# Six-sublayer decoder on eight cores: GpSimd's split tiles held at three places, the adapter's choice made in the first layer

## The chip, the cores and the metric

The kernel runs on the 8 cores of one Trainium2 chip. Each core computes one of the 8 sequences of the batch from its own copy of the inputs, and no core waits for another. The metric is the device time in microseconds of the slowest core. TensorE is the matrix engine (PE in the profile), VectorE is DVE, ScalarE is ACT, GpSimd is POOL, and SyncE (SP) issues all transfers. On-chip data lie in SBUF; the matrix engine writes to PSUM banks.

## The reference

The input `x` has 8 sequences of 128 rows and 512 columns, all in fp32. Two layers of three sublayers are added to it:

```python
x = x + L0_attn(layernorm(x))                 # 32 heads of 128, 8 key heads, weights as 4-bit codes and scales
x = x + L0_xattn(layernorm(x), ctx, mask)     # 32 heads of 128, position bias, padding mask, RMS norm in front
x = x + L0_ffn(layernorm(x))                  # softmax over 8 experts, two kept, low-rank expert products
x = x + L1_attn(layernorm(x))                 # 32 heads of 16, 8 key heads, causal, rotated
x = x + L1_xattn(layernorm(x), ctx)           # 32 heads of 128, 8 key heads, biases
x = x + L1_ffn(layernorm(x))                  # dense product and bias, plus one of three adapters
# layernorm: (x - mean) / sqrt(var + eps).  In L1_ffn, per sequence b:
seg = searchsorted(lora_start_indices, b, side='right') - 1
adapter = clip(seg - 1, 0, 2)                 # used only where seg > 0
```

## The kernel before

The text calls the first sublayer SELFATT, the second CROSS0 (the second layer of the kernel's own count), then come moe, NARROW, CROSS1 and ffn. All weights are cut into 77 blocks of 128 x 2048 fp32 (1 MB), four tiles of 128 x 512 each. `block_order` lists them in the order in which TensorE uses them; the 20 blocks of SELFATT are codes that VectorE dequantizes, all others are split for an exact product: a high part in fp32r and the rest, the low part. ScalarE makes the high part in halves of a block (`high`, L255). The low part, raw minus high, is made in part by GpSimd, tile by tile (`low_gpsimd`, L265), and in part by VectorE (`low_vector`, L273). `pool_tiles(n)` says how many of the four tiles of block n GpSimd makes: 0 or 1 in CROSS0, 2 behind it; VectorE makes the rest of each half. There are five raw and five split slots. A load of block n waits until the low parts of block n - 5 are made; a split of block n waits until TensorE has used block n - 5. `split_end(task)` says up to which block an engine may go when it calls `low` or `high` at a task.

Each engine runs its own list in order, with waits on counting semaphores written out by hand. GpSimd's list is short: the tiles of `low`, the sum of the two rotated halves into `q_tok` and `k_tok` (`add_rotated`), for each normalization the power -0.5 of the variance that makes `factor` (`norm`, L1553), and two bias additions. In CROSS0 a tile with a `pool_window` waits for the masked scores of its step (`scores_biased`).

The blocks around the change are numbered 49 (`CROSS0 o5`), 50 (`CROSS1 k0`), 51 and 52 (`CROSS0 o6`, `o7`), 53 (`moe a`), 54 (`CROSS1 k1`), 55 (`moe b`), 56 (`NARROW q`), 57 (`CROSS1 v0`), 58 (`NARROW o`), 59 to 62 (first blocks of `steps(CROSS1)`: q0, q1, v1, q2). GpSimd calls `low` up to block 56 in the loop over CROSS0 steps, then `norm("moe")`, then `low` up to 57, 58 and 59, then `norm(NARROW)`, then block 60, then `add_rotated` for the NARROW queries, then 61 and 62.

The last CROSS0 step is done in two halves of two heads. Its probabilities go: scores on TensorE, mask and row maximum on VectorE (L1287, L1290), exponentials on ScalarE (L982), sum inverted and multiplied on VectorE (`normalize`, L1295 to L1306), turned on TensorE between the high and the low products of block 51, copied by ScalarE (L973), attention product (L781), block 52's product, `add_y` (L1182). Then the normalization for moe: VectorE writes the centered rows in two halves (L1189, `centered_ready`), TensorE turns them, ScalarE and VectorE make xT, VectorE makes the variance, GpSimd its power, and VectorE waits for it (`factor_ready`). The gate's product, a chain of small VectorE operations that picks two experts (L1446 to L1464) and `hidden` (L1466) follow, then block 55's product and the NARROW normalization of the same form. `rotate_narrow` (L1257, L1262) needs its `factor`.

`choose_adapter` is four VectorE operations on 4 numbers a row (L1386 to L1390). They compare the batch number with the start indices, which SP loads in the group `rows`, each row broadcast to 128 partitions.

Of the kernel before, what the change touches and what calls it, by code (L numbers as in the profile page):

```python
# [108 lines left out]
def pool_tiles(n):  # L109

    layer, kind, i = ORDER[n]
    if n in CODE_NUMBER:
        return 0
    if layer == CROSS0:
        return int(kind == "o" or (kind == "v" and i != 1) or (kind, i) in (("k", 0), ("k", 1)))
    return 2
# [74 lines left out]
class WeightStream:  # L191


    def __init__(self, nc, ctx, dram):
        self.dram = dram
        self.raw = ctx.enter_context(nc.sbuf_tensor("weights_raw", [128, RAW_SLOTS, BLOCK], F32))
        self.split = ctx.enter_context(nc.sbuf_tensor("weights_split", [128, SPLIT_SLOTS, 2, BLOCK], F32R))
        self.loaded = [[ctx.enter_context(nc.semaphore(f"block_loaded{i}_{half}")) for half in range(2)]
                       for i in range(RAW_SLOTS)]

        def sem(name):
            return ctx.enter_context(nc.semaphore(name))
        self.dequantized = sem("tile_dequantized")
        self.high_done = sem("half_block_high")
        self.pool_low = sem("tile_low_gpsimd")
        self.dve_low = sem("block_low_vector")
        self.used = sem("block_used")
        self.scores_biased = sem("scores_masked")
        self.next = {"load": 0, "high": 0, "pool": 0, "dve": 0}

# [47 lines left out]
    def low_gpsimd(self, pool, end, hold=0):  # L258

        for unit in self._take("pool", POOL_LOW_BEFORE[end] - hold):  # L260
            n, t = POOL_TILES[unit]
            if pool_window(n) is not None:
                pool.wait_ge(self.scores_biased, pool_window(n) + 1)
            pool.wait_ge(self.high_done, 2 * SPLIT_BEFORE[n] + 1 + t // 2)
            pool.tensor_tensor(self.split_tiles(n, LO, t, t + 1), self.raw_tiles(n, t, t + 1),  # L265
                               as_f32(self.split_tiles(n, HI, t, t + 1)), ALU.subtract).then_inc(self.pool_low, 1)
# [31 lines left out]
def decoder(nc, a, out):  # L298
    with ExitStack() as ctx:
# [143 lines left out]
        head_bias_loaded = [sem(f"head_bias_loaded{i}") for i in range(3)]  # L443
        stats_step, centered_ready, norm_turned = sem("norm_step"), sem("centered_ready"), sem("norm_turned")
        half_set = sem("half_set")
# [15 lines left out]
        scored, biased, maxed, exped = sem("scored"), stream.scores_biased, sem("row_max"), sem("exped")  # L461
        inverted, probs_ready = sem("sum_inverted"), sem("probs_ready")
        probs_turned, probsT_ready, attended = sem("probs_turned"), sem("probsT_ready"), sem("attended")
# [82 lines left out]
        for task in [t for t in tasks if t[0] == SELFATT and t[1] in "kq"] + [(NARROW, "q", 0)]:  # L546
# [6 lines left out]
                  (bias_q, "bias_q"), (bias_k, "bias_k"), (up_w, "ffn_up"), (batch_number, "batch_number")]  # L553
        rows = [(bias_o, "bias_o"), (bias_ffn, "bias_ffn"), (starts_i, "starts")]

        @block.sync
        def _(sp):
# [22 lines left out]
            for to, name in tables:  # L580
                sp.dma_start(to[:], a[name]).then_inc(tables_loaded, 16)
            load(2 * RAW_SLOTS + 2)
            sp.dma_start(masked_scores[:], a["contextT"]).then_inc(context_loaded, 16)
# [562 lines left out]
        def _(dve):  # L1146
# [36 lines left out]

            def norm(number, between=nothing, before_low=nothing):

# [41 lines left out]
                if not low_first:  # L1227
                    low_parts()
                dve.wait_ge(factor_ready, number + 1)
                if rms:  # L1230
# [104 lines left out]
            def cross_attention_step(layer, s):  # L1335
# [37 lines left out]
                if (CROSS1, "v", 1) in step_blocks(layer, s):  # L1373
                    low((CROSS1, "v", 1))
                if 2 <= s <= STEPS:
                    low((layer, "o", s - 2))
# [6 lines left out]
            def choose_adapter():  # L1383

                dve.wait_ge(rows_loaded, 16 * len(rows))
                chain(dve.tensor_copy(starts_f[:], starts_i[:]), adapter_step)  # L1386
# [30 lines left out]
            for s in range(STEPS + 2):  # L1417
                self_attention_step(s)
                if s == 3:
                    scales_low(1)  # L1420
                if s == 4:
                    dve.wait_ge(tables_loaded, 16 * len(tables))
                    dve.tensor_scalar(pad_add[:], mask_bytes[:], 1.0, -MASKED, ALU.subtract, ALU.mult)
                    dve.tensor_reduce(row_any[:], mask_bytes[:], AX.X, ALU.max).then_inc(mask_ready, 1)
                    dve.tensor_scalar(bias_q_scaled[:], bias_q[:], HD ** -0.5, None, ALU.mult)
            last_o = (SELFATT, "o", STEPS - 1)
            values_of_step(0)
# [7 lines left out]
            for s in range(STEPS + 1):  # L1435
                cross_attention_step(CROSS0, s)
                if s == 3:
                    choose_adapter()
            last_o = (CROSS0, "o", STEPS - 1)
# [32 lines left out]
            add_y(("moe", "b", 0))  # L1472
            norm(NORM_OF[NARROW])

            low(("moe", "b", 0), hold=2)
            dve.wait_ge(used, NUMBER[NARROW, "q", 0] + 1)
# [257 lines left out]
```

## Time and profile before

| what | us |
|---|---|
| median of 3 runs | 418.29 |
| lowest and highest run | 416.68, 420.77 |
| the profiled execution | 419.1 |
| its span on the slowest core (core 4) | 417.6 |
| spans of the eight cores | 406.9 to 417.6 |
| busy in the span: TensorE, VectorE, ScalarE, GpSimd | 374.8, 293.6, 239.6, 116.8 |

The time of an execution is a little more than the span, which runs from the first to the last instruction. All times of rows are microseconds from the start of the span on core 4. A timeline row gives start, duration, engine, line, operation and tiles; several operations in a row on one line are merged (x2, x8), and the bracket says how long the engine had been idle before and which work ended the idle time. TensorE's granted clock (PEclk) is 1.0 at 2.4 GHz and 0.5 at 1.2 GHz. Operations of TensorE overlap their neighbours, so starts are the better measure there.

### The profile page before, as it was taken

The numbers are of one execution on the slowest core, as the hardware profiler recorded it, in microseconds if no ns is written. First come the engines' busy times: TensorE is split into PE (matmuls) and PEld (weight loads), VectorE is DVE, ScalarE is ACT, GpSimd is POOL, SyncE is SP. The second block draws the span as 40 slices with busy tenths as digits, with TensorE's granted clock in tenths as the row PEclk, the third lists the DMA queues.
The fourth block names the chain that finished last, engine by engine and source line by source line (L and its number), as shares of the span: only waits on it lengthen the run. The fifth ranks groups of instructions, "written<-read, shape, count | busy, mean of one in ns | idle before, by whom it ended". The sixth has DMA issues, their size and how long they took to land.

```text
span 417.6 us, 6376 instructions; the slowest of 8 cores (406.9 to 417.6 us)
## 1 busy us (share of the span) xinstructions
PE 374.8 (90%) x1681; PEld 269.3 (64%) x1681; DVE 293.6 (70%) x441; ACT 239.6 (57%) x541; POOL 116.8 (28%) x96
## 2 busy tenths in 40 slices
PE   1899999999998688899899998687899989999996
PEld 1345555555565467688688886565668666777864
DVE  1488666777647768989858878675796357888733
ACT  4013444444664677878768878356384367888630
POOL 0012111111311110222020245853720086674501
PEclk9899999999999869999989999898999999999999
DMA  7999999998877999999999985993348037891000
GB/s 151 263 284 262 287 249 241 293 298 230 236 220 203 273 339 272 266 345 266 275 323 325 291 202 157 287 322 102 114 67 286 2 97 261 246 265 41 0 2 25
DMA packets 28754, 90.49 MB, mean 217 GB/s; under 512 B 4352, under 2 KB 5120, under 8 KB 28720
## 3 DMA queue, kind: packets, MB, share of 16 engines
q1 hardware_dynamic: 28720, 90.09, 74.4%
q8 instruction: 15, 0.25, 0.2%
q14 instruction: 19, 0.16, 0.1%
HBM read 89.81 MB, written 0.26 MB: 216 GB/s over the span
## 4 chain that ended last, share of the span: by engine, by line
PE 60%; DMA 14%; DVE 12%; issue 7%; ACT 4%; SPq 1%; DVEq 0%; POOL 0%; ACTq 0%; POOLq 0%
PE y_bank L173 8%; PE proj_bank L157 8%; DMA weights_raw<-weights_q 7%; PE proj_bank L173 7%; PE y_bank L157 6%; PE proj_bank L162 4%; PE score_bank L767 4%; DVE weights_split L273 4%; DMA weights_raw<-weights_o 3%; PE turn_bank L625 3%; PE y_bank L162 3%; PE outT_bank L789 3%; DMA weights_raw<-weights_v 3%; PE probsT_bank L625 3%; ACT weights_split L255 2%
## 5 line engine op out<-in xcount | busy, mean ns | idle before, releaser
L255 ACT ACTIVATE weights_split<-weights_raw 128x1024 fp32r<-128x1024 f32 x114 | 116.3, 1053 | 33.9 <-DMA weights_raw<-weights_v 13.1
L265 POOL TENSOR_TENSOR weights_split<-weights_raw,weights_split 128x512 fp32r<-128x512 f32 x67 | 94.6, 1435 | 144.0 <-DVE masked_scores L1287 84.1
L273 DVE TENSOR_TENSOR weights_split<-weights_raw,weights_split 128x1024 fp32r<-128x1024 f32 (+1 forms) x89 | 115.6, 1335 | 8.9 <-ACT weights_split L255 7.2
L173 PE MATMUL y_bank<-weights_raw,v_step 128*128 128x512 f32 x88 | 45.9, 610 | 0.0
L157 PE MATMUL proj_bank<-weights_split,xT 128*128 128x512 f32 x144 | 40.1, 423 | 4.6 <-ACT xT L952 3.4
L157 PE MATMUL proj_bank<-weights_split,contextT 128*128 128x512 f32 x160 | 41.8, 403 | 1.6 <-DVE v_step L1381 1.6
L157 PE MATMUL y_bank<-weights_split,outT 128*128 128x512 f32 x144 | 37.7, 404 | 0.6 <-ACT outT L991 0.4
L157 PEld LDWEIGHTS proj_bank<-weights_split,contextT 128*128 128x128 f32 x160 | 29.3, 188 | 9.4 <-issue 3.3
L157 PEld LDWEIGHTS proj_bank<-weights_split,xT 128*128 128x128 f32 x144 | 27.4, 200 | 10.7 <-issue 5.6
L982 ACT ACTIVATE probs<-score_bank,neg_max 128x128 f32<-128x128 f32 x74 | 26.2, 367 | 14.0 <-DVE neg_max L1290 13.9
L157 PEld LDWEIGHTS y_bank<-weights_split,outT 128*128 128x128 f32 x144 | 27.3, 192 | 8.3 <-issue 1.9
L173 PE MATMUL proj_bank<-weights_raw,v_step 128*128 128x512 f32 x64 | 31.2, 592 | 0.0
L1542 POOL TENSOR_TENSOR q_tok<-direct,crossed 128x512 f32<-128x512 f32 x9 | 11.5, 1275 | 65.5 <-DVE crossed L1248 65.1
L973 ACT ACTIVATE probsT<-probsT_bank 128x512 f32<-128x512 f32 (+1 forms) x24 | 13.8, 575 | 24.4 <-PE probsT_bank L625 24.4
L1290 DVE TENSOR_REDUCE neg_max<-score_bank 128x4 f32<-128x512 f32 (+1 forms) x19 | 12.8, 675 | 21.0 <-PE score_bank L767 19.3
L620 PE MATMUL proj_bank<-scales,row_choice 128*128 128x512 f32 x27 | 18.4, 681 | 9.5 <-DVE scales L1406 8.5
L173 PEld LDWEIGHTS y_bank<-weights_raw,v_step 128*128 128x128 f32 x88 | 16.3, 194 | 10.5 <-issue 8.9
L1169 DVE SCALAR_TENSOR_TENSOR weights_raw<-weights_raw,proj_bank 128x512 f32<-128x512 int32 x27 | 18.4, 681 | 5.9 <-DMA weights_raw<-weights_q 3.1
L162 PE MATMUL proj_bank<-weights_split,contextT 128*128 128x512 f32 x80 | 22.3, 400 | 0.0
L162 PE MATMUL y_bank<-weights_split,outT 128*128 128x512 f32 x72 | 21.7, 424 | 0.0
L625 PEld LDWEIGHTS probsT_bank<-ident,probs 128*128 128x128 f32 x104 | 12.2, 142 | 14.4 <-issue 13.5
L620 PE MATMUL turn_bank<-scales,row_choice 128*128 128x512 f32 x27 | 20.9, 773 | 0.0
(222 smaller groups left out, 645.0 us busy)
## 6 DMA issues: line engine op xcount, KB each, us to landing
weights_raw<-weights_q SPq DMA_DIRECT2D x50, 512.0 KB, 10.2
weights_raw<-weights_o SPq DMA_DIRECT2D x50, 512.0 KB, 9.4
weights_raw<-weights_k SPq DMA_DIRECT2D x24, 512.0 KB, 11.5
weights_raw<-weights_v SPq DMA_DIRECT2D x24, 512.0 KB, 9.8
head_mask<-in_position_bias SPq DMA_DIRECT2D x8, 256.0 KB, 9.6
head_mask<-in_scales SPq DMA_DIRECT2D x6, 256.0 KB, 11.0
kT_step<-in_scales SPq DMA_DIRECT2D x4, 256.0 KB, 10.1
weights_raw<-weights_moe_a SPq DMA_DIRECT2D x2, 512.0 KB, 9.1
```

The source lines that it names most:

```text
L157: pe.matmul(out, stationary(HI, kt), moving(part, kt), start=first and kt == 0 and part == HI, stop=False, skip_group_check=True)
L162: done = pe.matmul(out, stationary(LO, kt), moving(HI, kt), start=False, stop=last and kt == KT - 1, skip_group_check=True)
L173: done = pe.matmul(out, stationary(kt), moving(kt), start=first and kt == 0, stop=last and kt == KT - 1, skip_group_check=True)
L255: act.activation(self.split_tiles(n, HI, half * h, half * (h + 1)), self.raw_tiles(n, half * h, half * (h + 1)), ACT.Copy).then_inc(self.h ...
L265: pool.tensor_tensor(self.split_tiles(n, LO, t, t + 1), self.raw_tiles(n, t, t + 1), as_f32(self.split_tiles(n, HI, t, t + 1)), ALU.subtra ...
L273: dve.tensor_tensor(self.split_tiles(n, LO, a, z), self.raw_tiles(n, a, z), as_f32(self.split_tiles(n, HI, a, z)), ALU.subtract).then_inc( ...
L620: pe.matmul(bcast_bank(r), row_choice[:, row:row + 1].broadcast_to([128, 128]), scales[:, r // SCALE_ROWS, :], start=True, stop=True).then ...
L625: last = pe.transpose(bank[:, h * 128:(h + 1) * 128], tok[:, h * 128:(h + 1) * 128], ident[:])
L767: last = pe.matmul(bank[:, h * 128:(h + 1) * 128], qT[:, h, :], keys, start=not masks, stop=True, skip_group_check=True)
L973: act.activation(probsT[:, cols_of(heads)], turned_probs(layer, s, part)[0][:, cols_of(heads)], ACT.Copy)\
L982: last = act.activation(probs_slot(layer, s)[:, h * S:(h + 1) * S], src[:, h * S:(h + 1) * S], ACT.Exp, bias=neg_max[:, slot(layer, s), h: ...
L1169: dve.scalar_tensor_tensor(raw, raw.bitcast(I32), 8.0, row, ALU.subtract, ALU.mult)\
```

## The change

1. `pool_tiles` gives GpSimd no tile of blocks 51 and 52; VectorE makes their whole low part.
2. GpSimd waits at three more places: in front of block 53's tiles until all of CROSS0's probabilities are normalized (`probs_ready` at 17), in front of block 54's until both halves of moe's centered rows are written (`centered_ready` at 6), in front of block 57's until those of NARROW are (`centered_ready` at 8).
3. In step 7 of CROSS0 VectorE leaves out `low((CROSS0, "o", 5))`; block 54's low half is so made in step 8, behind the last normalization of probabilities.
4. In the NARROW normalization VectorE makes the low half of block 58 in front of its wait for `factor` instead of behind it.
5. `choose_adapter` moves from CROSS0's step 3 to SELFATT's step 4, and the transfer of the start indices from the group `rows` to the end of the group `tables`.

```diff
@@ pool_tiles
     if layer == CROSS0:
-        return int(kind == "o" or (kind == "v" and i != 1) or (kind, i) in (("k", 0), ("k", 1)))
+        return int((kind == "o" and i < STEPS - 2) or (kind == "v" and i != 1) or (kind, i) in (("k", 0), ("k", 1)))
@@ low_gpsimd
                 pool.wait_ge(self.scores_biased, pool_window(n) + 1)
+            for task, semaphore, count in ((("moe", "a", 0), self.probs_ready, 2 * STEPS + 1),
+                                           ((CROSS1, "k", 1), self.centered_ready, 2 * NORM_OF["moe"] + 2),
+                                           ((CROSS1, "v", 0), self.centered_ready, 2 * NORM_OF[NARROW] + 2)):
+                if n == NUMBER[task] and t == 0:
+                    pool.wait_ge(semaphore, count)
             pool.wait_ge(self.high_done, 2 * SPLIT_BEFORE[n] + 1 + t // 2)
@@ SP
-        rows = [(bias_o, "bias_o"), (bias_ffn, "bias_ffn"), (starts_i, "starts")]
+        rows = [(bias_o, "bias_o"), (bias_ffn, "bias_ffn")]
...
                 sp.dma_start(to[:], a[name]).then_inc(tables_loaded, 16)
+            sp.dma_start(starts_i[:], a["starts"].partition_broadcast(128)).then_inc(tables_loaded, 16)
@@ norm on VectorE
+                before_factor()
                 dve.wait_ge(factor_ready, number + 1)
@@ cross_attention_step
-                if 2 <= s <= STEPS:
+                if 2 <= s <= STEPS and (layer, s) != (CROSS0, STEPS - 1):
                     low((layer, "o", s - 2))
@@ choose_adapter
-                dve.wait_ge(rows_loaded, 16 * len(rows))
+                dve.wait_ge(numbers_set, 2)
@@ SELFATT, s == 4
-                    dve.wait_ge(tables_loaded, 16 * len(tables))
+                    dve.wait_ge(tables_loaded, 16 * (len(tables) + 1))
...
                     dve.tensor_scalar(bias_q_scaled[:], bias_q[:], HD ** -0.5, None, ALU.mult)
+                    choose_adapter()
@@ CROSS0 loop
                 cross_attention_step(CROSS0, s)
-                if s == 3:
-                    choose_adapter()
@@ behind add_y(("moe", "b", 0))
-            norm(NORM_OF[NARROW])
-
-            low(("moe", "b", 0), hold=2)
+            norm(NORM_OF[NARROW], before_factor=lambda: low(("moe", "b", 0), hold=2))
```

## Rows read from the trace of the kernel before

**Rows 1.** The page: its first line, and one row of its DMA issues.

```profile
span 417.6 us, 6376 instructions; the slowest of 8 cores (406.9 to 417.6 us)
...
weights_raw<-weights_q SPq DMA_DIRECT2D x50, 512.0 KB, 10.2
```

**Rows 2.** Chain of waits, 235 to 340 us: start, us, what.

```profile
257.21 1.94 DVE weights_split L273
...
263.06 1.38 DVE probs L1306
```

**Rows 3.** Timeline of VectorE: start, us, engine, line, operation, out<-in, count, [idle before].

```profile
246.28 2.92 DVE L273 TENSOR_TENSOR weights_split<-weights_raw,weights_split 128x512 fp32r<-128x512 f32 x2
...
260.43 1.37 DVE L1306 TENSOR_TENSOR probs<-probs,inv_sum 128x256 f32<-128x256 f32 x1
...
399.61 0.42 DVE L1306 TENSOR_TENSOR probs<-probs,inv_sum 128x256 f32<-128x256 f32 x1
```

**Rows 4.** Timeline of GpSimd, 255 to 298 us.

```profile
255.53 12.24 POOL L265 TENSOR_TENSOR weights_split<-weights_raw,weights_split 128x512 fp32r<-128x512 f32 x8 [7.41 <-DVE masked_scores L1287]
...
275.22 0.55 POOL L1553 TENSOR_TENSOR factor<-var_eps,minus_half 128x1 f32<-128x1 f32 x1 [1.91 <-DVE var_eps L1221]
276.05 2.54 POOL L265 TENSOR_TENSOR weights_split<-weights_raw,weights_split 128x512 fp32r<-128x512 f32 x2 [0.28 <-ACT weights_split L255]
...
293.88 0.55 POOL L1553 TENSOR_TENSOR factor<-var_eps,minus_half 128x1 f32<-128x1 f32 x1 [3.00 <-DVE var_eps L1221]
294.40 3.53 POOL L265 TENSOR_TENSOR weights_split<-weights_raw,weights_split 128x512 fp32r<-128x512 f32 x2
```

**Rows 5.** Timeline of TensorE, 257 to 286 us.

```profile
257.81 2.03 PE L157 MATMUL y_bank<-weights_split,outT 128*128 128x512 f32 x8
...
268.40 2.10 PE L157 MATMUL y_bank<-weights_split,outT 128*128 128x512 f32 x8 [0.18 <-ACT outT L991]
...
284.36 0.79 PE L625 MATMUL turn_bank<-ident,direct 128*128 128x128 f32 x4 [2.17 <-DVE direct L1466]
```

**Rows 6.** Timeline of VectorE from `add_y` through the routing, 272 to 284 us.

```profile
272.09 0.68 DVE L1182 SCALAR_TENSOR_TENSOR x_stream<-y_bank,x_stream 128x512 f32<-128x512 f32 x1
...
272.89 1.04 DVE L1189 SCALAR_TENSOR_TENSOR centered<-row_sum,x_stream 128x256 f32<-128x256 f32 x2
...
276.62 0.17 DVE L1446 TENSOR_REDUCE neg_top<-probsT_bank 128x1 f32<-128x8 f32 x1 [0.58 <-PE probsT_bank L162]
276.89 0.47 DVE L1447 TENSOR_TENSOR neg_top<-neg_top,factor 128x1 f32<-128x1 f32 x1
...
280.93 1.14 DVE L1461 TENSOR_SCALAR share<-key,best_key,best 128x8 f32<-128x8 f32 x1
282.17 1.11 DVE L1464 TENSOR_TENSOR shares<-share 128x8 f32<-128x8 f32 x1
```

**Rows 7.** Timeline of VectorE through the NARROW normalization, 290 to 297 us.

```profile
290.22 0.69 DVE L1182 SCALAR_TENSOR_TENSOR x_stream<-y_bank,x_stream 128x512 f32<-128x512 f32 x1 [2.45 <-PE y_bank L162]
...
291.03 0.76 DVE L1189 SCALAR_TENSOR_TENSOR centered<-row_sum,x_stream 128x256 f32<-128x256 f32 x2
...
294.60 2.17 DVE L273 TENSOR_TENSOR weights_split<-weights_raw,weights_split 128x1024 fp32r<-128x1024 f32 x1 [0.86 <-POOL factor L1553]
296.69 0.74 DVE L1257 SCALAR_TENSOR_TENSOR direct<-proj_bank,factor,cos 128x512 f32<-128x512 f32 x1
```

**Rows 8.** Timeline of TensorE around the NARROW turns, 300 to 302 us.

```profile
300.03 0.30 PE L903 MATMUL turn_bank<-ident,k_tok 128*128 128x128 f32 x1 [1.08 <-DVE k_tok L1482]
...
300.54 1.18 PE L162 MATMUL proj_bank<-weights_split,contextT 128*128 128x512 f32 x4
```

**Rows 9.** A stretch: its us; busy PE, PEld, DVE, ACT, POOL; PEclk, DMA, GB/s.

```profile
286.00:287.00 1.00, 0.80 (x2) 0.74 (x3) 1.00 (x2) 0.90 (x4) 0.00 (x0) 0.50 0.00 0
```

**Rows 10.** Timeline of VectorE in the first layer, and the adapter's first operation.

```profile
94.34 0.69 DVE L1290 TENSOR_REDUCE neg_max<-score_bank 128x4 f32<-128x512 f32 x1 [2.59 <-PE score_bank L767]
...
200.15 0.16 DVE L1386 CAST starts_f<-starts_i 128x4 f32<-128x4 int32 x1
```

More of the change, by code:

```diff
@@ L208, in __init__ @@
         self.scores_biased = sem("scores_masked")
+        self.probs_ready, self.centered_ready = sem("probs_ready"), sem("centered_ready")
         self.next = {"load": 0, "high": 0, "pool": 0, "dve": 0}
@@ L443, in decoder @@
         head_bias_loaded = [sem(f"head_bias_loaded{i}") for i in range(3)]
-        stats_step, centered_ready, norm_turned = sem("norm_step"), sem("centered_ready"), sem("norm_turned")
+        stats_step, centered_ready, norm_turned = sem("norm_step"), stream.centered_ready, sem("norm_turned")
         half_set = sem("half_set")
@@ L461, in decoder @@
         scored, biased, maxed, exped = sem("scored"), stream.scores_biased, sem("row_max"), sem("exped")
-        inverted, probs_ready = sem("sum_inverted"), sem("probs_ready")
+        inverted, probs_ready = sem("sum_inverted"), stream.probs_ready
         probs_turned, probsT_ready, attended = sem("probs_turned"), sem("probsT_ready"), sem("attended")
@@ L1182, in add_y, with norm @@
                 chain(dve.scalar_tensor_tensor(x[:], y_bank, 1.0, x[:], ALU.mult, ALU.add, accum_out=row_sum[:]), stats_step)
-            def norm(number, between=nothing, before_low=nothing):
+            def norm(number, between=nothing, before_low=nothing, before_factor=nothing):
                 for half in range(2) if number != NORM_OF[SELFATT] else ():
```

## The prediction

> **What bounds the kernel now.** I read the page first: the span is 417.6 us on the slowest core [rows 1], the profiled execution took 419.1 us and the median of the runs is 418.29. So 1.5 us lie outside the span, and this execution stands 0.8 us above the median; the sum below is made in its span and its difference is put on the median. Next I read the chain of waits between 235 and 340 us, the stretch that the change touches. There VectorE stands on the chain between the second layer's last exponentials and its last output product, with operations that are longer than their size [rows 2]: 1.38 us for 256 columns, where the same line takes 0.42 us in the later layer [rows 3]. Then the timeline of GpSimd: in just that stretch it runs eight low tiles in one go, 255.53 to 267.77 us [rows 4], where two tiles that nothing disturbs take 2.54, so 1.27 each. The timelines of TensorE and VectorE give the distances from one hand-over to the next [rows 3, 5 to 8]. Behind 344 us the chain is nearly all TensorE, so a shift that arrives there reaches the end.
>
> **What the three holds let through.** GpSimd works its list in order. The run of eight tiles is that of blocks 51 and 52 (one each), 53, 54 and 55; two more are block 56; then comes the power that makes `factor` (L1553, at 275.22). The loop over CROSS0 steps asks for all tiles up to block 56 before `norm("moe")`, and the calls up to `(CROSS1, "k", 1)` ask for 57, 58 and 59 before `norm(NARROW)`. So the hold at block 54 puts six tiles (54, 55, 56) between the centered rows and the first power, and the hold at block 57 puts six (57, 58, 59) between the next centered rows and the second power. Before, these tiles were done while the powers' inputs were not there yet. That is the argument of this forecast: the holds remove a contention, and put a queue in front of a value that VectorE waits for.
>
> **Blocks 51 and 52 to VectorE.** One more 128x512 piece each. That of block 51 is made in the step-6 group at 246.28 [rows 3], behind which the keys and the probabilities wait. A 512-column operation alone takes 0.68 [rows 6], and 2.92 for one piece of 512 and one of 1024 columns beside GpSimd (merged in one row) makes 0.97 of it: 0.6 to 1.0, taken 0.6, all on the path. The piece of block 52 ends in idle time before the next scores: nothing, 0.6 if that idle is gone.
>
> **The last probabilities.** `low` behind step 7 (1.94 us at 257.21 [rows 2]) moves behind the normalization, and GpSimd stands still until it is through. VectorE starts it at 259.1 at the latest, as now, and up to 1.2 earlier; each half costs about 0.95 in place of 2.6 (260.43 to 263.06 [rows 2, 3]). TensorE's high products of block 51 end at 257.81 + 2.03 + 0.6 = 260.4 [rows 5], when both halves are ready or nearly so (0 to 0.7 of stall; I take 0). Both turns (0.44), four low products at the full clock (0.9) and two attention halves (0.85, plus 0.1 of hand-over) follow: block 52's product starts at 262.7 instead of 268.40 [rows 5], 5.7 earlier. ScalarE's copy, the low half and `add_y` at 272.09 [rows 6] keep their distance. The `centered` rows take 1.04 beside a tile and 0.76 without one [rows 6, 7], so they end at 273.93 - 5.7 - 0.3 = 267.9: **-6.0**.
>
> **First power.** Six tiles of 1.27 from 267.9 end at 275.5, the power (0.55 [rows 4]) at 276.1. It ended at 275.77. Although everything before it came 6.0 earlier, it is late by 0.3. `neg_top` starts behind it at 276.4 (the gate's product has long been there) against 276.62. The routing chain then runs with GpSimd standing at block 57, and loses what its small operations paid beside a tile: 1.14 and 1.11 against some 0.2 for one alone, and 0.47 against 0.17, together 2.1 [rows 6]. `hidden` ends at 284.2 - 0.2 - 2.1 = 281.9, **-2.3** (its reader stands at 284.36 [rows 5]). So 3.7 of the 6.0 are lost here.
>
> The Trainium skill (SBUF — State Buffer, "Who interferes with whom") says that a VectorE operation with two inputs in SBUF and a GpSimd operation that reads SBUF exclude each other for a whole instruction. By that, a victim can wait for at most one tile, and the rows above with excesses of 0.9 to 1.0 under a tile of 1.27 agree. The same rule speaks against the change, as a held tile meets other operations later.
>
> **Second power.** `add_y` comes at 290.22 - 2.3 = 287.9 and `centered` ends 1.6 later [rows 7], at 289.5. Six tiles are 7.6, and the low of block 58, which VectorE now makes in `before_factor`, runs into them: such a meeting made two tiles take 3.53 instead of 2.54 [rows 4], so 1.0 more. The tiles end at 298.1, the power at 298.65, and `rotate_narrow` starts at 298.8 instead of 296.69: **+2.1**. Moving `low(("moe", "b", 0))` ahead of the wait takes its 2.17 [rows 7] off VectorE's path; without it the start would be about a microsecond later still.
>
> **Behind the second power.** GpSimd's next work is again two tiles (block 60, as now), until 301.2, and only then the sum that makes `q_tok`, 1.27, to 302.5. Before, the crossed half came at 298.22 and the sum was done at 299.63. TensorE turns the queries at 302.6 instead of about 300.3, +2.3. It has then waited some 5.5 us. In this trace it came back from such waits at half the clock: 0.50 at 286 after 2.2 us of idle [rows 9, 5]; before the query turn it had waited only 1.1, and the products behind kept their full-clock 1.18 [rows 8]. Four transposes (0.44) and four products (about 0.95 of 1.18 [rows 8]) at half the clock add 1.3. So the layer's scores start **3.6** late, and ScalarE's next copies and exponentials wait for this product. From there on the distances are those of before.
>
> **The rest.** The adapter's four operations (from 200.15, 0.27 from each start to the next, 1.1 in all [rows 10]) leave the second layer: 0 to -1.1, taken 0, since the chain does not pass through them. In the first layer they stand behind step 4, and delay the dequantizing on which TensorE's row broadcasts wait; VectorE is idle 2.6 us once a step there [rows 10], so they cost 0, or 1.1 if TensorE meets them. The `starts` transfer goes from the rows' group to the tables', 2 KB either way and well ahead of its reader: 0, on SP's queue too. SP's other queue: blocks 59 to 64 load behind GpSimd's tiles of 54 to 59. The tightest is block 62, released at about 292 and landing some 10 us later [rows 1], before ScalarE copies it at 305: hidden, 2 to 3 us if a load took 15. Blocks 56 and 57 load earlier, as VectorE frees their slots: nothing, since none is awaited.
>
> **Sum:** -6.0 + 3.7 + 4.4 (to +2.1) + 0.2 + 1.3 = +3.6. The span becomes 421.2, the median 418.3 + 3.6 = **421.9 us**. The bounds that count: the extra piece up to +0.4, the stall at the last probabilities +0.7, the adapter -1.1 to +1.1, the clock 0 to 1.3, a tile beside VectorE's other work 1.27 to 1.53.
>
> **The rivals.**
> - *The first layer pays too* (slower). TensorE's broadcast in the step after the adapter waits on a dequantized row; the four operations push that row by 1.1. If it arrives late, the time is 423.0; above 0.6 of it the result passes 1%. For it: TensorE has no gap there. Against it: VectorE's idle 2.6 us a step. With the other upper bounds 1.1 more, 424.1. Chance 0.37 for everything above 422.5.
> - *The clock stays up* or the second wait is shorter. Without the 1.3 the time is 420.6; if one pair of tiles is already through, 418 to 420. For it: TensorE kept its clock once here. Against it: that wait was 1.1 us, this one 5.5. Chance 0.12.
> - *Only the contention goes* (faster). The powers are not late, and what is left is -6.0 - 2.1: about 410. It needs shorter tiles: 14 of them stand in the two queues and in front of `q_tok`, so 0.26 less each (1.01) gives no change and 0.56 less (0.71) gives 1%. The undisturbed pair in the rows makes 1.27. It decides if the powers start within 2 us of `centered`. Chance 0.08.
> - *The forecast itself*, 420.5 to 422.5: 0.43.
> - That a hold is never reached in time to hold anything is excluded: block 53 comes third in the run that starts at 255.53, and with 51 and 52 gone GpSimd stands in front of it before the scores.
>
> **Numbers.** Over 1% slower is above 422.5, over 1% faster below 414.1, about what a measurement of this kernel can tell from no change. Faster 0.08, within 1% 0.12 + 0.43 = 0.55, slower 0.37. The range reaches from 415.5, into the faster cases, to 424.5, the first rival with its bounds.
>
> **What would show it.** GpSimd idle from 248 to about 259, then two tiles, a stop until the first `centered`, six tiles and the power; `neg_top` directly behind the power with `hidden` 14 us after `centered`; block 52's product within 5 us of block 51's; TensorE idle near 6 us twice. The forecast is wrong if the power comes right behind `var_eps`, if block 52's product starts more than 7 or less than 5 us earlier, or if the steps before 235 us get longer.

## The result, and the profile after

| | before | after |
|---|---|---|
| median of 4 runs | 418.49 | 423.14 |
| lowest and highest | 416.68, 420.77 | 422.19, 424.32 |
| profiled execution, its span | 419.1, 417.6 | 422.19, 420.7 |
| spans of the eight cores | 406.9 to 417.6 | 412.5 to 420.7 |
| busy TensorE, VectorE, ScalarE, GpSimd | 374.8, 293.6, 239.6, 116.8 | 374.8, 286.8, 239.5, 113.3 |

The ratio is 1.012, with a 95% interval of 1.0073 to 1.0166: the changed kernel is slower, by 4.65 us between the medians (423.14 - 418.49), where 3.6 were forecast. VectorE's busy time on the slowest core fell by 6.8 us, and the kernel is still longer.

The page of after begins as below. The slowest core is now core 1, all rows of after are of that core, and its line numbers are a few higher than before.

```profile
span 420.7 us, 6370 instructions; the slowest of 8 cores (412.5 to 420.7 us)
```

Timeline of GpSimd in after, 241 to 301 us. It answers to [rows 4]:

```profile
241.22 4.81 POOL L271 TENSOR_TENSOR weights_split<-weights_raw,weights_split 128x512 fp32r<-128x512 f32 x3 [13.09 <-DVE masked_scores L1295]
257.31 4.32 POOL L271 TENSOR_TENSOR weights_split<-weights_raw,weights_split 128x512 fp32r<-128x512 f32 x2 [11.28 <-DVE probs L1314]
265.43 7.50 POOL L271 TENSOR_TENSOR weights_split<-weights_raw,weights_split 128x512 fp32r<-128x512 f32 x6 [3.80 <-DVE centered L1196]
272.88 0.55 POOL L1558 TENSOR_TENSOR factor<-var_eps,minus_half 128x1 f32<-128x1 f32 x1
288.30 8.50 POOL L271 TENSOR_TENSOR weights_split<-weights_raw,weights_split 128x512 fp32r<-128x512 f32 x6 [14.87 <-DVE centered L1196]
296.76 0.55 POOL L1558 TENSOR_TENSOR factor<-var_eps,minus_half 128x1 f32<-128x1 f32 x1
297.27 2.49 POOL L271 TENSOR_TENSOR weights_split<-weights_raw,weights_split 128x512 fp32r<-128x512 f32 x2
299.71 1.26 POOL L1547 TENSOR_TENSOR q_tok<-direct,crossed 128x512 f32<-128x512 f32 x1
```

Three holds, three idle times that end with `probs` or `centered`, and twice six tiles with a power directly behind them. Neither power waits for its input: no bracket stands on L1558.

Timeline of VectorE in after, answering to [rows 3, 6, 7]:

```profile
255.73 0.42 DVE L1314 TENSOR_TENSOR probs<-probs,inv_sum 128x256 f32<-128x256 f32 x1
...
264.46 0.76 DVE L1196 SCALAR_TENSOR_TENSOR centered<-row_sum,x_stream 128x256 f32<-128x256 f32 x2
...
266.21 0.15 DVE L1228 TENSOR_SCALAR var_eps<-mean_var 128x1 f32<-128x1 f32 x1
...
273.54 0.16 DVE L1449 TENSOR_TENSOR std<-var_eps,factor 128x1 f32<-128x1 f32 x1 [6.46 <-POOL factor L1558]
273.64 0.17 DVE L1453 TENSOR_REDUCE neg_top<-probsT_bank 128x1 f32<-128x8 f32 x1
273.91 0.16 DVE L1454 TENSOR_TENSOR neg_top<-neg_top,factor 128x1 f32<-128x1 f32 x1
...
277.65 0.29 DVE L1468 TENSOR_SCALAR share<-key,best_key,best 128x8 f32<-128x8 f32 x1
278.05 0.17 DVE L1471 TENSOR_TENSOR shares<-share 128x8 f32<-128x8 f32 x1
278.40 0.75 DVE L1473 SCALAR_TENSOR_TENSOR direct<-proj_bank,inverse,shares 128x512 f32<-128x512 f32 x1 [0.18 <-DVE shares L1471]
...
290.00 1.94 DVE L279 TENSOR_TENSOR weights_split<-weights_raw,weights_split 128x1024 fp32r<-128x1024 f32 x1
297.49 0.75 DVE L1265 SCALAR_TENSOR_TENSOR direct<-proj_bank,factor,cos 128x512 f32<-128x512 f32 x1 [5.56 <-POOL factor L1558]
...
299.83 1.29 DVE L1487 TENSOR_TENSOR k_tok<-masked_scores 128x128 f32<-128x128 f32 x1 [0.17 <-DVE masked_scores L1270]
```

The probabilities cost 0.42 a half where they had cost 1.37, and the two small operations of the routing 0.29 and 0.17 where they had cost 1.14 and 1.11. In exchange VectorE stands idle twice for the power, 6.46 and 5.56 us.

Timeline of TensorE in after, answering to [rows 5, 8]:

```profile
260.21 2.10 PE L157 MATMUL y_bank<-weights_split,outT 128*128 128x512 f32 x8 [0.18 <-ACT outT L998]
...
279.30 1.08 PE L632 MATMUL turn_bank<-ident,direct 128*128 128x128 f32 x4 [5.82 <-DVE direct L1473]
...
281.43 3.75 PE L157 MATMUL y_bank<-weights_split,outT 128*128 128x512 f32 x8 [0.20 <-issue]
...
301.38 0.45 PE L910 MATMUL turn_bank<-ident,k_tok 128*128 128x128 f32 x1 [6.12 <-DVE k_tok L1487]
301.62 1.06 PE L632 MATMUL turn_bank<-ident,q_tok 128*128 128x128 f32 x4
302.33 2.05 PE L162 MATMUL proj_bank<-weights_split,contextT 128*128 128x512 f32 x4
```

And four stretches of after (us of the stretch; busy PE, PEld, DVE, ACT, POOL; PEclk; DMA, GB/s):

```profile
268.00:273.00 5.00, 5.00 (x23) 4.07 (x22) 0.00 (x0) 0.15 (x1) 5.00 (x5) 1.00 0.64 142
...
281.00:286.00 5.00, 4.80 (x13) 3.70 (x12) 1.82 (x2) 3.11 (x7) 0.00 (x0) 0.53 0.00 0
286.00:292.00 6.00, 5.32 (x25) 3.85 (x24) 4.95 (x10) 2.57 (x4) 3.70 (x3) 1.00 0.00 0
...
301.00:304.00 3.00, 2.62 (x9) 2.36 (x10) 1.67 (x4) 0.60 (x1) 2.48 (x2) 0.50 0.04 12
```

TensorE comes back from each of its two waits at 1.2 GHz (PEclk 0.53 and 0.50 in the stretches behind them). Block 55's product (281.43) takes 3.75 us for its eight high parts where block 52's (260.21) takes 2.10. Before, with a shorter wait, the same eight parts lay between the two:

```profile
286.20 2.97 PE L157 MATMUL y_bank<-weights_split,outT 128*128 128x512 f32 x8 [0.20 <-issue]
```

**The same stretch on all cores.** The cores are not in step, so distances between landmarks are compared. The table gives their medians over the eight cores, in us, for before, after and every experiment. *centered*: from the start of the last `v_step` copy of CROSS0 to the end of moe's centered rows. *power 1*: to the end of the first power. *hidden*: to its end. *add*: to the start of `add_y` behind block 55. *power 2*: to the end of the second power. *turn*: to the start of the query turn. *scores*: to the start of the scores behind it. *whole*: the median of the cores' own distances from the first landmark to the scores, which need not be the sum of the row.

| kernel | centered | power 1 | hidden | add | power 2 | turn | scores | whole |
|---|---|---|---|---|---|---|---|---|
| before | 28.7 | 1.8 | 7.9 | 6.1 | 5.0 | 5.7 | 1.6 | 56.8 |
| after | 22.2 | 8.2 | 5.7 | 6.5 | 10.8 | 4.3 | 2.6 | 60.3 |
| e1, no holds | 25.2 | 1.8 | 8.1 | 6.0 | 5.6 | 4.3 | 1.6 | 51.7 |
| e2, first hold only | 23.7 | 4.1 | 9.1 | 6.5 | 5.1 | 4.3 | 1.6 | 54.3 |
| e3, powers first | 22.2 | 1.8 | 10.2 | 6.9 | 5.1 | 4.7 | 1.5 | 52.5 |
| e4, tiles placed by hand | 23.7 | 1.8 | 6.5 | 6.3 | 6.3 | 3.7 | 1.6 | 50.0 |
| e5, without the third hold | 22.2 | 8.2 | 9.1 | 7.0 | 5.1 | 4.3 | 1.6 | 57.3 |
| e6, without the second hold | 23.7 | 4.1 | 5.7 | 5.8 | 10.8 | 4.3 | 2.6 | 57.0 |
| e7, adapter back | 22.2 | 8.2 | 5.7 | 6.8 | 10.8 | 4.3 | 2.6 | 60.5 |
| e8, clock kept | 22.2 | 8.2 | 5.7 | 5.0 | 10.8 | 4.3 | 1.6 | 57.7 |
| e9, only the holds | 22.9 | 8.2 | 5.7 | 6.9 | 9.8 | 5.8 | 2.6 | 61.9 |
| e10, e4 tuned | 22.2 | 1.8 | 7.6 | 6.1 | 6.0 | 5.0 | 1.6 | 51.2 |

In after the stretch is 3.5 us longer than before. From the same first landmark to `add_y` of CROSS1 the median core takes 88.2 instead of 84.6, 3.6 more. So what is lost here is not given back by then. Executions in which one die ran at a lower clock are left out of all times, medians and rows of the table, which leaves e3, e5 and e9 one run each and e1 and e6 two, and the rows of e1 and e6 the four cores of the other die.

### The profile page after: what moved, and what is told of

It reads as the page before. It is cut to its first block, busy times and chain, and to the rows that moved or that the text cites. A ratio compares the mean times of both kernels' runs of the same rounds, so it can differ in the third digit from the quotient of the medians.

```text
span 420.7 us, 6370 instructions; the slowest of 8 cores (412.5 to 420.7 us)
## 1 busy us (share of the span) xinstructions
PE 374.8 (89%) x1681; PEld 268.0 (64%) x1681; DVE 286.8 (68%) x441; ACT 239.5 (57%) x541; POOL 113.3 (27%) x94
## 4 chain that ended last, share of the span: by engine, by line
PE 65%; DMA 12%; DVE 7%; issue 6%; ACT 3%; POOL 3%; SPq 2%; DVEq 0%; ACTq 0%; POOLq 0%
PE proj_bank L157 9%; PE y_bank L173 8%; PE y_bank L157 7%; PE proj_bank L173 7%; PE proj_bank L162 5%; PE score_bank L774 5%; PE turn_bank L632 4%; PE y_bank L162 3%; DMA weights_raw<-weights_o 3%; PE outT_bank L796 3%; DMA weights_raw<-weights_q 3%; POOL weights_split L271 3%; DMA weights_raw<-weights_k 3%; PE probsT_bank L632 3%; DMA weights_raw<-weights_v 3%
## 5 line engine op out<-in xcount | busy, mean ns | idle before, releaser
L256 ACT ACTIVATE weights_split<-weights_raw 128x1024 fp32r<-128x1024 f32 x114 | 116.8, 1055 | 35.5 <-DMA weights_raw<-weights_v 15.5
L271 POOL TENSOR_TENSOR weights_split<-weights_raw,weights_split 128x512 fp32r<-128x512 f32 x65 | 91.3, 1428 | 155.5 <-DVE masked_scores L1295 89.6
L157 PE MATMUL proj_bank<-weights_split,contextT 128*128 128x512 f32 x160 | 42.2, 405 | 0.9 <-DVE v_step L1389 0.6
L157 PE MATMUL proj_bank<-weights_split,xT 128*128 128x512 f32 x144 | 37.6, 403 | 4.5 <-ACT xT L959 3.2
L157 PEld LDWEIGHTS proj_bank<-weights_split,xT 128*128 128x128 f32 x144 | 25.7, 188 | 10.0 <-issue 5.4
L1016 ACT ACTIVATE qT<-turn_bank 128x512 f32<-128x512 f32 x17 | 10.1, 594 | 24.3 <-PE turn_bank L632 24.3
L162 PE MATMUL proj_bank<-weights_split,contextT 128*128 128x512 f32 x80 | 23.5, 418 | 0.0
## 6 DMA issues: line engine op xcount, KB each, us to landing
weights_raw<-weights_v SPq DMA_DIRECT2D x24, 512.0 KB, 10.9
```

The costliest lines, as they stand in the source:

```text
L157: pe.matmul(out, stationary(HI, kt), moving(part, kt), start=first and kt == 0 and part == HI, stop=False, skip_group_check=True)
L162: done = pe.matmul(out, stationary(LO, kt), moving(HI, kt), start=False, stop=last and kt == KT - 1, skip_group_check=True)
L256: act.activation(self.split_tiles(n, HI, half * h, half * (h + 1)), self.raw_tiles(n, half * h, half * (h + 1)), ACT.Copy).then_inc(self.h ...
```

## The experiments

All kernels are the changed one with one thing changed each, except e4 and e10, which combine several, and e9, which is the kernel before with one part of the change. Times are medians. They come from three chips, on which the kernel before has different medians: 414.35 beside e1 to e4, 419.86 beside e5, e6, e8 and e9, and 415.85 beside e7 and e10. So times of different groups are not to be compared with each other, nor with the 418.49 and 423.14 above. A ratio to before is an estimate with a 95% interval and not the quotient of the two medians; the distances in the traces are the finer measure.

**e1: no holds at all.** Everything else of the change stays.

```diff
-            for task, semaphore, count in ((("moe", "a", 0), self.probs_ready, 2 * STEPS + 1),
...
+            for task, semaphore, count in ():
```

> The changed kernel without its three added waits, all its other edits kept. If the loss is the queue of six tiles in front of each power, the first power ends within 2 to 4 us of the centered rows instead of 8.2, the second within 3 instead of 9.2, and the time is 415 to 418 us, since the contention at the last probabilities comes back and only the low half of block 54, moved behind them, is saved. If the loss sits in the other edits (the adapter in the first layer, the pieces of blocks 51 and 52 on VectorE), the time stays at 421 us or above.

Measured: 409.36 and 410.89 (the kernel before beside it: 413.87 to 416.6), ratio 0.9833 (0.9659 to 1.0007), so by the times alone a gain is not quite clear of noise. The trace is clearer: the powers end 1.8 and 3.5 us behind `centered` (before 1.8 and 2.6), and the stretch is 5.1 us shorter than before and 8.5 shorter than in after. So the holds are the whole loss. The other edits gain by themselves, and more than expected: 3.5 of it lies ahead of `centered`, and 1.4 between the second power and the query turn, where block 58's low half no longer stands, while the second power, beside that half, comes 0.6 later. Which of the edits makes the 3.5 no run shows.

**e2: the first hold only** (the tuple keeps its first entry).

> The changed kernel with the hold in front of block 53 alone. By the queue theory the centered rows of moe still end some 22.3 to 23 us after the last copy of values (22.2 with all holds, 28.5 before); eight tiles of 1.27 then stand between the last probabilities and the first power, which ends at about 27 instead of 30.4; the routing chain pays 1 to 2 us of contention again; the second power ends 2.7 us behind its centered rows. Sum 5 us under the kernel before: about 413.5 us. If the gain at the last probabilities needed GpSimd to stand still until the centered rows, the rows end at 24 or later and the time is 416 us or more.

Measured: 412.48 in four runs, ratio to before 0.9897 (0.9802 to 0.9992). `centered` comes at 23.7, a little later than the 22.3 to 23 expected, and the power 4.1 behind it. The routing shows what tiles cost that run beside it. Timeline of VectorE in e2, on core 7:

```profile
270.22 1.16 DVE L1447 TENSOR_TENSOR std<-var_eps,factor 128x1 f32<-128x1 f32 x1 [2.35 <-POOL factor L1556]
...
271.56 1.05 DVE L1452 TENSOR_TENSOR neg_top<-neg_top,factor 128x1 f32<-128x1 f32 x1
...
276.18 0.82 DVE L1466 TENSOR_SCALAR share<-key,best_key,best 128x8 f32<-128x8 f32 x1
277.11 1.11 DVE L1469 TENSOR_TENSOR shares<-share 128x8 f32<-128x8 f32 x1
```

The same four operations take 0.16, 0.16, 0.29 and 0.17 in after, so 3.4 less; the whole way from power to `hidden` is 9.1 against 5.7. So these four carry the whole difference, and the chain's other operations pay nothing. I had expected 1 to 2 of this contention.

**e3: all holds stay, but each power is asked for ahead of the held tiles.** Only the order of GpSimd's list changes.

```diff
             for s in range(STEPS + 1):
                 for task in step_blocks(CROSS0, s):
-                    low(task)
+                    stream.low_gpsimd(pool, min(split_end(task), NUMBER["moe", "a", 0] + 1))
             norm(NORM_OF["moe"])
-            low((CROSS0, "o", STEPS - 1))
-            for task in ("moe", "a", 0), (CROSS1, "k", 1):
-                low(task)
-
+            stream.low_gpsimd(pool, NUMBER[NARROW, "q", 0] + 1)
             norm(NORM_OF[NARROW])
+            stream.low_gpsimd(pool, NUMBER[CROSS1, "v", 0] + 1)
+            add_rotated((NARROW, "q", 0), q_tok)
             low(("moe", "b", 0))
-            add_rotated((NARROW, "q", 0), q_tok)
```

(`norm(...)` is the call that makes the power.)

> All three holds kept, but each power is listed ahead of the held tiles, and the rotated sum ahead of block 58's tiles. If the order in GpSimd's list is the whole cause, the centered rows stay at 22.2, the first power ends 1.8 us behind them and the second 2.7 us, the routing pays some contention: 6 to 7 us under the kernel before, 411 to 412.5 us. If the holds cost through late loads instead (slots of blocks 54 and 57 free later), block 62 is awaited by ScalarE and the time is 415 us or more.

Measured: 411.06 in a single run, so the time has no interval; the trace is of that run. Timeline of GpSimd in e3, on core 2:

```profile
262.68 0.55 POOL L1558 TENSOR_TENSOR factor<-var_eps,minus_half 128x1 f32<-128x1 f32 x1 [4.89 <-DVE var_eps L1228]
263.20 7.51 POOL L271 TENSOR_TENSOR weights_split<-weights_raw,weights_split 128x512 fp32r<-128x512 f32 x6
283.75 1.44 POOL L1558 TENSOR_TENSOR factor<-var_eps,minus_half 128x1 f32<-128x1 f32 x1 [13.04 <-DVE var_eps L1228]
```

The six tiles behind the first power are those that stood in front of it in after, and take as long. The stretch is 7.8 us shorter. GpSimd still stands until the probabilities are through, so its idle time is not the price; the queue in front of the powers is. A part comes back: the six tiles now run beside the routing, which takes 10.2 instead of 5.7.

**e4: one hold, and the other tiles placed by hand.** Tiles up to block 55 before the first power; then GpSimd waits for `hidden`, and makes blocks 56 to 58 while TensorE does block 55's product.

```diff
-            for task, semaphore, count in ((("moe", "a", 0), self.probs_ready, 2 * STEPS + 1),
-                                           ((CROSS1, "k", 1), self.centered_ready, 2 * NORM_OF["moe"] + 2),
-                                           ((CROSS1, "v", 0), self.centered_ready, 2 * NORM_OF[NARROW] + 2)):
+            for task, semaphore, count in ((("moe", "a", 0), self.probs_ready, 2 * STEPS + 1),):
...
-                    low(task)
+                    stream.low_gpsimd(pool, min(split_end(task), NUMBER["moe", "b", 0] + 1))
             norm(NORM_OF["moe"])
...
+            pool.wait_ge(hidden_ready, 1)
+            stream.low_gpsimd(pool, NUMBER[NARROW, "o", 0] + 1)
             norm(NORM_OF[NARROW])
+            add_rotated((NARROW, "q", 0), q_tok)
             low(("moe", "b", 0))
-            add_rotated((NARROW, "q", 0), q_tok)
```

> Hold in front of block 53 kept, tiles of 53, 54 and 55 behind it, then the first power, then a hold until hidden is scaled, tiles of 56, 57 and 58, the second power, the rotated sum, and only then 59 and 60. By the queue theory every waited-for value comes without tiles in front, and the routing chain runs without contention: hidden ends 30.5 us after the last copy of values (38.5 before, 36.1 in the changed kernel), and the time is about 409.5 us (0.979 of before). By the rival that contention is small and the clock decides, it is no better than with powers first.

Measured: 411.13 in three runs (410.1 to 412.08), ratio to before 0.9857 (0.9736 to 0.9977), where 0.979 was expected. The stretch is 50.0, 6.8 below before. `hidden` comes at 32.1 behind the first landmark where 30.5 was expected, because the tiles of 54 and 55 meet VectorE's work ahead of `centered`: it is 23.7 in e2, e4 and e6, where they do, and 22.2 in after, e3, e5 and e10, where they are held or stand behind the power.

**e5: holds 53 and 54, not 57.** **e6: holds 53 and 57, not 54.** Each takes one entry out of the tuple.

> The changed kernel without the hold in front of block 57 (NARROW's centered rows). By the queue theory the second power ends 3.5 us behind its centered rows instead of 9.2, the query turn keeps its place behind it and the clock its full level: 6.7 us saved there, 1 to 2 us given back as the routing chain meets block 57's tiles. Time about 418 us. If that hold costs little because block 58's low half fills VectorE's wait, the time stays above 421 us.

> The changed kernel without the hold in front of block 54 (moe's centered rows). The first power ends some 4 us behind the centered rows instead of 8.2, the rows end 1.5 us later since tiles meet the low half of block 56, and the routing stays free of contention as GpSimd stands at block 57: hidden 2.5 us earlier than in the changed kernel, about 420.6 us. By the rival that this hold's removal of contention pays for its queue, no earlier at all: 423 us.

Measured: e5 420.18 (one run), e6 416.25 and 418.41, ratio 0.99 (0.9732 to 1.0067), before beside them 419.86. These times can't price a hold; the traces can. In the stretch the third hold costs 60.3 - 57.3 = 3.0 and the second 60.3 - 57.0 = 3.3, so they are nearly equal; I had expected about 5 of the third and 2.5 of the second. For the third hold the table shows the two sides: power 2 and scores 6.7 dearer, the routing 3.3 cheaper. For the second: power 1 later by 4.1, `centered` earlier by 1.5, and a little on the add.

**e7: the adapter's choice back in CROSS0's step 3**, its transfer back in the group `rows`.

> The changed kernel with the adapter's choice and the transfer of the start indices back where they were. If the four operations are what stretched the first layer, the distance from the row maximum of step 4 to that of step 5 is 11.11 us again, as before, instead of 11.48, and the distances behind step 5 of the second layer's end stay those of the changed kernel. One look only, since 0.4 us is under what a median tells.

Measured: 419.92 in one run, before beside it 415.85, so this time alone tells nothing. The trace does. In the first layer the distance between the row maxima of two neighbouring steps is 11.11 us in before and in e7, and in the step with the adapter it is 11.47 to 11.49 on the eight cores of after. VectorE's rows there, in after:

```profile
82.70 0.69 DVE L1298 TENSOR_REDUCE neg_max<-score_bank 128x4 f32<-128x512 f32 x1 [2.58 <-PE score_bank L774]
...
83.72 0.16 DVE L1394 CAST starts_f<-starts_i 128x4 f32<-128x4 int32 x1
...
84.52 0.16 DVE L1398 TENSOR_TENSOR adapter_on<-begun_count,adapter_number 128x3 f32<-128x3 f32 x1
84.92 0.69 DVE L1176 SCALAR_TENSOR_TENSOR weights_raw<-weights_raw,proj_bank 128x512 f32<-128x512 int32 x1 [0.24 <-DVE adapter_on L1398]
...
94.19 0.69 DVE L1298 TENSOR_REDUCE neg_max<-score_bank 128x4 f32<-128x512 f32 x1 [2.60 <-PE score_bank L774]
```

The chain of waits shows where it gets through, in after and then at the same place in before:

```profile
85.63 0.13 issue
85.75 0.47 PE proj_bank L627
```

```profile
86.16 0.23 PE proj_bank L620
```

This is a row broadcast, which the kernel lets wait for a dequantized row. In after it starts 0.14 behind the end of the row that VectorE began at 84.92, and the gap and the longer piece make 0.37. The rows don't name that wait, so it is inferred from the order. So the four operations, 1.2 us of VectorE (83.72 to 84.92), cost 0.4 of the time.

**e8: TensorE kept busy through both waits.** 22 products into a bank that nobody reads stand before each wait, and change no output.

```diff
-            def stay_busy(products):
+            def stay_busy(products, bank=proj0):
...
+            stay_busy(22, turn0)
             pe.wait_ge(hidden_ready, 1)
@@ turn_narrow, at its start
+                stay_busy(22, turn0)
```

> The changed kernel with 22 products of zeros and ones into a free bank in each of TensorE's two waits (for hidden, for the rotated keys), so that it stands idle less than 1 us. If the half clock behind the waits costs what the rows say, the two transposes and four products in front of the layer's scores take 5.4 us instead of 6.7 and block 55's product follows hidden in 6.0 instead of 6.1 to 7.5: 1.3 to 2.5 us under the changed kernel, about 421 us. If the clock is no part of it, 423 us.

Measured: 420.66 in eight runs, before beside it 419.86, ratio 1.0061 (1.001 to 1.0112). The interval overlaps that of after (1.0073 to 1.0166), so again the trace has to tell. Timeline of TensorE in e8, on core 7:

```profile
273.38 5.20 PE L646 MATMUL turn_bank<-causal,identR 128*128 128x512 f32 x22
...
280.07 2.10 PE L157 MATMUL y_bank<-weights_split,outT 128*128 128x512 f32 x8 [0.61 <-ACT outT L1131]
...
298.67 1.18 PE L162 MATMUL proj_bank<-weights_split,contextT 128*128 128x512 f32 x4
```

and two of its stretches, with the granted clock behind the five engines' shares:

```profile
279.00:282.00 3.00, 2.38 (x13) 1.82 (x11) 1.82 (x2) 2.89 (x7) 0.00 (x0) 1.00 0.08 33
...
296.00:300.00 4.00, 2.82 (x15) 1.85 (x14) 3.28 (x6) 0.60 (x2) 4.00 (x4) 1.00 0.71 221
```

Block 55's eight parts take 2.10 instead of 3.75, and the four products behind the query turn 1.18 instead of 2.05. The add is 1.5 shorter than in after, the scores 1.0. The clock behind the two waits is thus 2.5 us of after. In before the first of these was paid in part already (6.1 for the add, against 5.0 here).

**e9: the kernel before with only the three holds.**

> The kernel before with the three holds and nothing else of the change. The powers come 8.2 and 9.2 us behind the centered rows as in the changed kernel; block 58's low half stands behind the second power again and costs about 2 us, the tiles of 51 and 52 and block 54's low half stand in front of the last probabilities and cost about 1.5 us: 426 to 427 us. If the holds cost only together with the pieces moved to VectorE, it is 418 us.

Measured: 427.86 in one run, before beside it 419.86. Alone the holds lengthen the stretch by 5.1 us. They remove nearly all of the contention ahead of `centered` by themselves (22.9 against 28.7), as e1's edits remove about half of it in another way (25.2). Both work on the same contention, so their gains don't add, but the price of the queue stays: the powers end 8.2 us behind their centered rows. `rotate_narrow` starts 12.04 us behind `add_y` here and 10.96 in after; block 58's low half behind the wait costs that 1.1, as the prediction had put it.

**e10: e4's idea with the adapter back**: tiles up to 53 before the power, block 54 behind it, then the wait for `hidden`, 55 and 56, the second power, 57.

> Adapter back in the second layer, hold in front of block 53, powers first, block 54 behind the first power, a hold until hidden is scaled, 55 and 56, the second power, 57, the rotated sum, then the rest. By the queue theory the centered rows end 22.2 us after the last copy of values, the first power 1.8 later, hidden 6.4 behind that, and the layer's scores stand some 48.5 us after the copy, where the kernel before has 56.8, the changed one 60.3 and the earlier schedule 50.0: about 410 us, 0.98 of before. If block 55's tiles, now behind hidden, keep block 55's product waiting for more than a microsecond, it is no better than the earlier schedule.

Measured: 412.1 in eleven runs, before beside it 415.85, ratio 0.9923 (0.989 to 0.9956), where 0.98 was expected. It beats the kernel before. Its stretch is 51.2 in the median of the cores, where 48.5 was expected and e4 has 50.0; by their ratios the two can't be told apart. Two things were missed. Block 54's tiles stand beside the start of the routing, which takes 7.6 instead of 6.4. And on six of eight cores the second power is late. Timeline of ScalarE in e10, on core 7:

```profile
278.69 1.06 ACT L256 ACTIVATE weights_split<-weights_raw 128x1024 fp32r<-128x1024 f32 x1 [4.20 <-DMA weights_raw<-weights_q]
279.93 1.06 ACT L256 ACTIVATE weights_split<-weights_raw 128x1024 fp32r<-128x1024 f32 x1 [0.18 <-DMA weights_raw<-weights_q]
280.89 0.37 ACT L961 ACTIVATE xT<-turn_bank 128x256 fp32r<-128x256 f32 x1
```

and of its GpSimd:

```profile
270.30 5.98 POOL L269 TENSOR_TENSOR weights_split<-weights_raw,weights_split 128x512 fp32r<-128x512 f32 x4 [5.29 <-DVE direct L1471]
282.61 1.44 POOL L1556 TENSOR_TENSOR factor<-var_eps,minus_half 128x1 f32<-128x1 f32 x1 [6.33 <-DVE var_eps L1225]
```

Block 60 loads into the slot of block 55, whose tiles now start only behind `hidden`, at 270.30. Its load is issued at 272.9, when two of those tiles can be done, and lands 5.7 us later. ScalarE's copy of block 60 stands in its list ahead of the NARROW xT copies, and waits 4.20 us for it. The variance, and with it the power, come late: a held tile holds a load too. (Which block it is follows from the lists; the rows show the issue, the wait and its end.)

## Why the prediction was right or wrong

The time was 423.14, 1.2 us above the forecast of 421.9 and inside the range. The likeliest case, 420.5 to 422.5, didn't come. The measured ratio is 1.2% above 1, with an interval from 0.7 to 1.7% that holds the 1% bound; a time above that bound had a chance of 0.37. The mechanism, contention removed and a queue put in front of both powers, is what e1 and e3 show. Two terms of the sum were too small.

Point by point, core 4 of before, on which the sum was made, against the medians of after (or core 1, where it shows a row):

- *Last probabilities*: block 52's product came 5.6 earlier against the first landmark (22.73 to 17.15), 5.7 forecast; `centered` 6.1 earlier (28.26 to 22.16), 6.0 forecast. Right.
- *First power*: 30.10 became 30.38, so 0.28 late, 0.3 forecast. Right.
- *Routing*: from the power to `hidden` 8.44 became 5.72. `hidden` is 2.4 earlier, 2.3 forecast. Right.
- *Block 55's product*: the clock at the first wait was taken as unchanged, although the same sum put a price on it at the second. This step failed. TensorE now waits 5.82 us there instead of 2.17, and the eight high parts take 3.75 instead of 2.97. From `hidden` to `add_y` it takes 6.05 to 7.47 on the eight cores, 6.50 in the median, against 6.01: so 0.5 that the sum lacked. With the clock kept (e8) it is 4.98.
- *Second power*: six tiles and 1.0 for the meeting with block 58's low half, 8.6 in all; the row gives 8.50. From `add_y` to `rotate_narrow` 10.9 were forecast, and 10.96 came. Right.
- *Query turn and scores*: from `rotate_narrow` to the scores 5.04 became 6.70, 1.7 more where 1.5 was forecast. The total is right by luck, since its two parts miss in opposite ways. The clock was put at 1.3 and costs 1.0 (e8). The turn was to come 0.2 later against `rotate_narrow` and comes 0.65 later. The sum had it wait for `q_tok`, which is done at 300.97; but the wait ends with `k_tok`, whose sum on VectorE takes 1.29 beside that of `q_tok` on GpSimd, and ends at 301.12.
- *Adapter*: taken 0, with 1.1 as the bound. Mis-sized: 0.4. VectorE's idle 2.6 us [rows 10] was the wrong row to rest on. It lies ahead of the row maximum, and the row that the broadcast seems to wait for is dequantized behind it. One of the prediction's own signs of being wrong, longer steps before 235 us, so came true by this 0.4.
- *Loads hidden*: right for the change, false for e10's order.

On that core the stretch grows from 56.1 to 60.3, by 4.2 where 3.6 was forecast, and with the adapter by 4.6; the medians of the cores give 3.6 + 0.4 = 4.0. The measured 4.65 (3.1 to 6.9 by its interval) can't choose between them. What stays open is the end of the kernel. On cores 1 and 5 of after the final ffn product ran at a lower clock than elsewhere. Chain of waits of after:

```profile
411.34 0.45 PE proj_bank L162 x4
411.79 3.28 PE y_bank L157 x8
```

In before it took 1.93. These two cores need 89.4 from CROSS1's `add_y` to the end and the others, and all of before, 87.8. As core 1 is the slowest, this bears on the measured time. But in e2, with one hold, five of eight cores do so and in e4 none, so it isn't shown that the change causes it.

The rival "the first layer pays too" named the right place with a third of its price. "Only the contention goes" needed powers within 2 us of `centered` and would have shortened the kernel by 8.1. e3 comes nearest at the first power (1.8; the second is at 3.5), and its stretch is only 4.3 shorter than before, as the contention moves into the routing. "The clock stays up" gave 2.3 us more than before; in e8, which keeps it at both waits, the stretch is 0.9 longer, the adapter's 0.4 comes on top, and the ratio stands for 2.6 us (0.4 to 4.7).

## What to carry to other kernels

Before a helper engine is held back, read its whole list: every small result that stands behind the held work, and that another engine waits for, is held too. Here a 0.55 us power stood behind six tiles of 1.25 us, and moving both powers in front of their tiles took 7.8 us off the stretch. Two edits that remove the same contention don't add their gains, but each keeps its own price, so price them singly. Moving helper work later also moves the loads that wait for its slots.

## What the runs showed of the hardware

- VectorE's smallest operations with two inputs in SBUF pay as much beside GpSimd's tiles as larger ones (1.37 instead of 0.42 for 256 columns). A 128x1 product took 0.16 alone and 1.05 to 1.16 beside a tile of 1.25 us (after, e2). The Trainium skill (SBUF — State Buffer, "Who interferes with whom") describes the exclusion for a whole instruction; the excess of 0.9 to 1.0 agrees. In e2 a reduction with one input, from a PSUM bank, at 271.31, took 0.15 beside the same tiles. From the power to `hidden` the chain pays 3.3 us in e2 and 4.5 in e3 against after, more than I expected.
- GpSimd pays too, even for one column a row. The second power took 0.55 us in before, after and e6 to e9, and 1.44 in e1 to e5 and e10, where VectorE's low half of block 58 (1.22 us from 283.56 in e3, on core 2) had just begun. In after the same half met the six tiles instead: they took 8.50 us against 7.50, and the half 1.94 against 1.22.
- TensorE came back at 1.2 GHz from waits of 5.8 and 6.1 us, and 22 unused products ahead of each kept 2.4 GHz. That shortened the work behind them by 2.5 us in the traces. The ratio to before, 1.0061 instead of 1.012, agrees but doesn't show it by itself, as the intervals overlap.
